# Attention and expert layer: combine weights transposed ahead of the sixth group's values, first and last tile rearranged

**Profiler page.** How to read it: one execution, slowest core, us unless ns; L and a number is a source line. 1 busy time by engine, 2 the same in 40 slices (tenths; PEclk the granted TensorE clock), 3 DMA queues, 4 the chain that set the end, 5 groups by cost and what they waited for, 6 DMA issues and landing times.

```text
span 571.7 us, 9893 instructions
## 1 busy us (share of the span) xinstructions
PE 537.0 (94%) x3594; PEld 334.3 (58%) x3594; DVE 483.9 (85%) x922; ACT 453.5 (79%) x724; POOL 223.8 (39%) x189
## 2 busy tenths in 40 slices
PE   4879999999999999999999999999999999999994
PEld 3555557665566656755566565756556565665542
DVE  4799897998879887998979988799887988599872
ACT  2776788887887888888889778879788888887872
POOL 6684432543235331544305433254224433155200
PEclk9999999999999999999999999999999999999997
DMA  6860007100171003500062000720016000440000
GB/s 186 302 239 18 4 1 260 56 2 2 29 244 42 3 2 115 200 1 3 2 225 90 1 2 4 257 57 1 3 47 232 20 2 2 127 170 1 4 1 19
DMA packets 27377, 42.56 MB, mean 74 GB/s; under 512 B 2504, under 2 KB 17920, under 8 KB 25152
## 3 DMA queue, kind: packets, MB, share of 16 engines
q1 hardware_dynamic: 27040, 41.77, 22.3%
q10 hardware_dynamic: 288, 0.16, 0.1%
HBM read 26.82 MB, written 2.25 MB: 51 GB/s over the span
## 4 chain that ended last, share of the span: by engine, by line
PE 62%; DVE 22%; ACT 7%; issue 6%; DMA 1%; SPq 1%; POOL 0%; ACTq 0%; DVEq 0%; POOLq 0%
PE y L428 16%; PE gate_up L370 7%; PE gate_up L372 6%; PE values_misc L474 6%; PE gate_up L371 6%; DVE row_max L900 5%; DVE u_buf L890 5%; DVE probs L909 3%; PE scores L463 3%; DVE row_max L901 3%; DVE s_buf L895 3%; ACT probs L686 3%; PE values_misc L444 2%; PE values_misc L485 2%; PE scores L444 2%
## 5 line engine op out<-in xcount | busy, mean ns | idle before, releaser
L1083 POOL TENSOR_TENSOR aw_buf<-s_buf,comb_all 128x512 f32<-128x512 f32 x128 | 166.8, 1304 | 272.5 <-DVE s_buf L895 173.2
L428 PE MATMUL y<-aw_buf,dn_t 128*128 128x512 f32 x256 | 137.2, 628 | 0.0
L370 PE MATMUL gate_up<-xn_hi,gu_lo 128*128 128x512 f32 x256 | 130.6, 510 | 5.2 <-ACT s_buf L662 2.9
L686 ACT ACTIVATE probs<-probs 128x768 f32<-128x768 f32 x128 | 106.5, 845 | 15.7 <-DVE probs L909 15.7
L895 DVE SCALAR_TENSOR_TENSOR s_buf<-s_buf,u_buf 128x512 f32<-128x512 f32 x128 | 104.6, 817 | 4.3
L662 ACT ACTIVATE s_buf<-gate_up,gate_bias 128x512 f32<-128x512 f32 x128 | 87.6, 684 | 17.8 <-PE gate_up L372 15.7
L372 PE MATMUL gate_up<-xn_hi,gu_hi 128*128 128x512 f32 x256 | 100.9, 394 | 0.0
L371 PE MATMUL gate_up<-xn_lo,gu_hi 128*128 128x512 f32 x256 | 100.4, 392 | 0.0
L668 ACT ACTIVATE u_buf<-gate_up,up_bias 128x512 f32<-128x512 f32 x128 | 87.7, 685 | 2.5 <-PE gate_up L372 2.5
L909 DVE TENSOR_TENSOR probs<-scores,bias 128x768 f32<-128x768 f32 x64 | 61.0, 953 | 20.3 <-PE scores L463 20.2
L890 DVE TENSOR_SCALAR u_buf<-u_buf 128x512 f32<-128x512 f32 x128 | 77.0, 602 | 0.5 <-ACT u_buf L668 0.5
(11 more groups left out here) (116 smaller groups left out, 675.5 us busy)
## 6 DMA issues: line engine op xcount, KB each, us to landing
comb_all<-comb_dram SPq DMA_DIRECT2D x16, 1024.0 KB, 7.1
q_rows<-qk_hi SPq DMA_DIRECT2D x16, 256.0 KB, 6.2
k_rows<-qk_hi SPq DMA_DIRECT2D x16, 256.0 KB, 6.1
x_in<-in_x SPq DMA_DIRECT2D x8, 256.0 KB, 3.2
probs<-in_gu_t SPq DMA_DIRECT2D x8, 256.0 KB, 6.2
bias<-dist_dram SPq DMA_DIRECT2D x4, 512.0 KB, 6.7
q_rows<-qk_lo SPq DMA_DIRECT2D x8, 256.0 KB, 6.2
k_rows<-qk_lo SPq DMA_DIRECT2D x8, 256.0 KB, 5.9
```

The source lines that it names most:

```text
L370: nc.tensor.matmul(dst, lo, rhs_hi, start=True, stop=False)
L428: nc.tensor.matmul(Y.ps[:], dn_t[:, k, :], aw_buf[:, k % AW_SLOTS, :], start=False, stop=False).then_inc(slot_free, 1)
L686: nc.scalar.activation(p, p, ACT.Exp).then_inc(probs_ready, 1)
L1083: nc.gpsimd.tensor_tensor(aw_buf[:, k % AW_SLOTS, :], s_buf[:, k % SU_SLOTS, :], comb_all[:, k // 2, :], ALU.mult).then_inc(weighted, 1)
```

**Starting point.**

- median time: 576.24 us (runs 573.49, 576.44, 576.24)
- profiled execution, its own time: 573.53 us
- its span: 571.7 us
- TensorE (PE) busy: 537.0 us, 94%
- VectorE (DVE) busy: 483.9 us, 85%
- ScalarE (ACT) busy: 453.5 us, 79%
- GpSimd (POOL) busy: 223.8 us, 39%
- chain that ended last: PE 62%, DVE 22%, ACT 7%, issue 6%
- granted TensorE clock: 0.995 of full speed

**Task.**

```python
def attention(x):                      # x: (16, 256, 128), normalised
    q, k, v = heads(x @ Wq.T + bq), heads(x @ Wk.T + bk), heads(x @ Wv.T + bv)
    sim = einsum("bhid,bhjd->bhij", q, k) + bias * SCALE + causal
    return merge(softmax(sim) @ v) @ Wo.T + bo

def experts(x):
    logits = x @ router_weight.T + router_bias
    topk_logits, topk_idx = top_k(logits, 4)
    combine = scatter(softmax(topk_logits), topk_idx)          # (N, 8)
    gate, up = split(einsum("nd,ejd->nej", x, gate_up_proj) + gate_up_bias)
    gate, up = minimum(gate, 7), clip(up, -7, 7)
    act = (up + 1) * gate * sigmoid(1.702 * gate)
    out = einsum("nei,edi->ned", act, down_proj) + down_bias
    return einsum("ned,ne->nd", out, combine)

xn = layernorm(x)
y = x + attention(xn) + experts(xn)
```

**Patch.** Three places are edited. In all tiles but the last, TensorE's `transpose_combine` moves from behind the values of the group with index 4 to behind the scores of the group with index 6, in front of the values of index 5; ScalarE's `copy_combine` moves from the end of group index 5 to the end of index 6. In the last tile, one down product and `transpose_heads(1)` move out of the group loop to stand between the values of index 6 and index 7. In the first tile, ScalarE loads the Silu table before it waits for the first gate; VectorE's split of the weights' last four parts is spread over chunks 4, 6, 8 and 10 and not 2, 4, 6 and 8, and the normalisation of the second tile moves from chunk 7 to chunk 12.

```diff
--- before.py
+++ after.py
@@ -569,23 +569,26 @@
                         project_q(M1)
                     if grp == 3 and not last:
                         project_k(M0)
-                    if grp < 6 or last and grp == 6:
+                    if grp < 6:
                         down(next(late))
                     if grp == 1 and not last:
                         router()
                     if grp == 7 and not last:
                         project_v()
+                    if grp == 6 and not last:
+                        transpose_combine()
                     if grp:
                         weigh_values(grp - 1)
                     if grp == 5:
-                        if not last:
-                            transpose_combine()
                         transpose_heads(0)
-                    if grp == 6:
+                    if grp == 6 and not last:
                         transpose_heads(1)
                 if not last:
                     pe.wait_ge(S[1].free, pr.released(S[1]))
                     gate_up(0)
+                else:
+                    down(next(late))
+                    transpose_heads(1)
                 weigh_values(7)
                 for k in late:
                     down(k)
@@ -722,6 +725,7 @@
             router_exp()
             copy_qk(0, GATE)
             copy_qk(1, UP)
+            load_table(ACT.Silu)
             act.wait_ge(biases_ready, 1)
             gate_up(0)
             copy_combine()
@@ -758,7 +762,7 @@
                         router_exp()
                     if grp == 3 and not last:
                         copy_qk(1, M0)
-                    if grp == 5 and not last:
+                    if grp == 6 and not last:
                         copy_combine()
                 if not last:
                     load_table(ACT.Silu)
@@ -979,9 +983,9 @@
                     activate(k - 1)
                     for j in pairs[1 if split else 0:] if t > 0 else ():
                         reduce_max(*j)
-                    if t == 0 and k in (2, 4, 6, 8):
-                        split_gu(k // 2 + 3)
-                    if t == 0 and k == 7:
+                    if t == 0 and k in (4, 6, 8, 10):
+                        split_gu(k // 2 + 2)
+                    if t == 0 and k == 12:
                         normalise()
                 pr.skip(M1, 2)
```

**Predicted.** No engine was taken to have much slack in the tile changes while the last scores are worked off. Tile changes +0.7, last tile -0.6, first tile +0.5 sum to +0.6 us: 576.6 us, 8 in 10 between 573.0 and 579.8.

**After the run.** The edit cost 1.2% of the run time.

The changed kernel takes 582.73 us (median of 5 runs, 580.86 to 584.09) against 576.24 us before (573.49 to 576.62). The ratio is 1.0118 with a 95% interval of 1.0092 to 1.0145: it is slower, outside the range that was forecast. The profiled execution has a span of 579.0 us where it had 571.7 us, at a granted TensorE clock of 0.996 where it was 0.995, so the clock is not the reason.

The account below looks back on a forecast made before the run.

Parts of the forecast that it names:

- the cost of the copies' move: Tile changes: ScalarE's two copies, about 1.1 us, meet 0.31 us idle; some 0.2 us may be pushed on: 7 x 0.1 = +0.7 us.
- The late broadcast of the combine weights: Tile changes: broadcast over 2 us later; GpSimd's first weighting waits about 2 us for it, the slots leave about as much.
- The way to the slow side: Late broadcast holds back the fifth chunk's gate 0.6 us per change, exponents 0.3 us: 581 us; slower by over 0.5% had 0.24.
- The transposes' move on TensorE: Tile changes: head transposes about 0.5 us earlier, VectorE's 0.35 us wait gone, mostly absorbed in its next wait of 0.33 us.
- The last tile: A 1.12 us down product leaves the sixth group's values' way; exponents about 0.8 us earlier, values keep about 0.6: -0.6 us.
- The first tile: A 0.68 us subtraction moves from where VectorE would have waited to a stretch where it never rests: +0.5 us.
- The early load of the Silu table: First tile: the table load ahead saves 0.3 us, which a wait for transferred rows swallows.

**Why the prediction was wrong.**

The main cause of the slowdown is a wait for a PSUM bank, a part of the memory into which TensorE writes its products. ScalarE's two copies of the combine weights empty bank M1, and TensorE needs the same bank for the next tile's value projection in the eighth group. With the copies moved one group later, TensorE stood idle ahead of the projection for 1.33 us in each of the first two tile changes, 9.5 us over the 7. The values, the copy of the heads, the last exponents, the table load and the first Silu of the next tile stood behind it in a chain; in the tile change that was followed they started 1.14 us later than the later start of the stretch alone explains. Putting only the two copies back, with all the rest of the change left, made 572.99 us of 582.73 us. Letting the values pass ahead of the projection, with the copies left late, made 574.34 us.

- **The step that failed** was the cost of the copies' move. The prediction weighed them as 1.1 us of ScalarE's time, found 0.31 us of idle time to take them, and summed 7 x 0.1 = +0.7 us (it spoke of some 0.2 us, and gave no working for the 0.1; neither is near what came). It asked what the copies push on ScalarE's own program and what reads their result, but not who waits for the bank that they empty. Measured by the distances between stores, a tile change grew by 1.11 us: 7 x 1.11 = 7.8 us and not 0.7. The copies' move alone cost more, 1.38 us in each (68.67 us between stores with it, 67.29 us without). It could have been read in advance: before the change the copies ended 1.2 us ahead of the projection (153.24 and 154.47 us), and the change puts them behind exponents that started at 154.22 us and ran 0.85 us, which is over 2.5 us later. The Trainium skill, page "Perfetto Trace Analysis", section "Matmuls", advises that independent groups of matmuls rotate through different PSUM banks so that the emptying of one overlaps the next; this trace agrees, since the projection shares its bank with the combine weights and lost 1.33 us at a time once they were copied out late. That another bank would have avoided it was not tried. Its page "PSUM — Partial Sum Buffer", section "Engine vs sequencer instructions", says that ScalarE's queue is strictly first in, first out and that matmuls start and complete in program order; the trace agrees, with ScalarE idle for 1.32 us ahead of the copy of the heads while the last exponents stood behind it.
- **The late broadcast of the combine weights** was rightly seen as late, but wrongly priced. It started at 158.66 and not 154.74 us, and the profile puts the first weighting's wait down to it. But the data that it weights were ready only at 164.72 + 0.69 = 165.41 us and it started at 165.55 us. These 0.14 us are no wait for the transfer: they lie between the two in the kernel before as well (162.82 and 162.96 us), and in all seven tile changes of both kernels (0.13 to 0.14 us). So the late broadcast cost nothing there; the prediction had a wait of about 2 us that the slots would take. The way to the slow side that the prediction named, the fifth chunk's gate held back by this broadcast, gave 581 us, near the time that came; that was chance. With the values ahead of the projection and the broadcast nearly as late, the slowdown was gone.
- **The transposes' move on TensorE** was judged nearly right. In the tile change at 150 us VectorE's wait of 0.35 us went, and its next wait grew from 0.33 to 0.77 us, as was said of it. Over all tile changes it still saves 0.22 us each (67.29 us per period with it, 67.51 us without), so it was a small gain of about 1.5 us and not nothing; the timed runs with and without it differ by 574.29 - 572.99 = 1.3 us.
- **The last tile** was right in mechanism and near in size: -0.6 us was forecast. The groups took 1.04 us less, and a part of it was lost behind them, where the down product now stands. The distance between the last two stores fell by 0.87 us, but two executions with the old last tile, the kernel before and the one with only the value projection and the values swapped, differ by 0.70 us there (61.34 and 60.64 us), at granted clocks of 0.70 and 0.92 in the last 10 us. With only the first and the last tile edited it was 60.16 us at a clock of 0.94; against 60.64 us at 0.92 the edit gave 0.48 us.
- **The first tile** was right as well: +0.5 us was forecast for a subtraction that left an idle place, +0.33 us was measured at the first bias addition, in one execution each and both at full clock up to there, with VectorE idle for 0.50 us in the old place of the subtraction. The early load of the Silu table gained nothing that lasted, because TensorE waited for the transferred rows behind it either way (1.61 us in the changed kernel, 1.53 us before).
- **The sum.** First and last tile together, with the tile changes left as they were, measured 574.29 us against 576.11 us, slightly faster; by the traces the two nearly cancel (+0.41 and -0.48 us), and the rest of this difference is not explained. The terms for the first and the last tile were sound, and the transposes' move was a small gain. The miss of 6 us (582.73 against 576.6 us) comes from the copies' move.

**What to carry to other kernels.**

An instruction that copies out of a PSUM bank does two things in such a program: it gives its result, and its semaphore frees the bank. Before such a copy is moved later, look up the next matmul that fills the same bank, and what stands behind that matmul on its engine; here a move of 1.1 us of copies cost 1.38 us in each of 7 tile changes. The idle time on the copies' own engine, 0.31 us, did not tell this; the cost came through the wait of the other engine. When producer and reader are moved together, measure the two moves apart: one was worth -0.22 us and the other +1.38 us per tile change.

**What was not expected of the hardware.**

The start of the program differs between executions by about 2 us, with the same instructions. Windows of the run with the copies put back (the columns after the window: its length, busy time and count of PE, PEld, DVE, ACT and POOL, then the granted TensorE clock, DMA share, GB/s):

```profile
24.00:35.00 11.00, 10.98 (x50) 7.85 (x51) 8.74 (x14) 8.54 (x13) 7.28 (x7) 0.84 1.00 360
35.00:50.00 15.00, 12.89 (x48) 7.11 (x47) 13.84 (x26) 9.44 (x14) 8.68 (x7) 0.89 0.18 66
```

The same windows of the changed kernel:

```profile
24.00:35.00 11.00, 10.27 (x52) 6.97 (x52) 9.99 (x15) 8.54 (x13) 7.93 (x7) 1.00 0.99 345
35.00:50.00 15.00, 12.43 (x54) 7.40 (x55) 14.79 (x26) 10.49 (x16) 8.88 (x8) 1.00 0.20 73
```

In the first of these executions the granted clock fell to 0.84 and 0.89 of full speed on average of the windows, which means part of the time at the lower of its two levels (1.2 and 2.4 GHz). Just ahead, from 17 to 24 us, PE was busy for 5.06 of 7 us, and in the changed kernel for 5.39 us; but the kernel before was busy for only 4.59 us there and had 1.00 in both windows, so this does not tell the two cases apart. With the copies put back the first bias addition came at 68.86 us and that of the changed kernel at 67.09 us. The kernel with the values first had the same dip (0.84 and 0.89) and its first bias addition at 69.08 us. This lies ahead of the stretch that the runs were to compare, and it is why the periods between stores are set beside the medians above. What decides whether an execution has the dip was not tried.

The end of the program differs too. In the last 10 us, where TensorE was busy for about 4 us, the granted clock was between 0.65 and 0.94 in the six profiled executions. The distance between the last two stores was 61.34 us at 0.70 and 60.64 us at 0.92, with the same instructions of the last tile. An effect of half a microsecond on the last tile can't be read from two such distances alone.
